# Attention output formed transposed from normalised P; mask added by VectorE out of PSUM, maximum subtracted by GpSimd

### Which function is being tuned?

```python
sim = jnp.einsum('bhwie,bhwje->bhwij', bq, bk2) * QK_SCALE      # 16 heads, windows of 32 queries x 64 keys
sim = jnp.where(mask, -jnp.finfo(sim.dtype).max, sim)
attn = jax.nn.softmax(sim, -1)
out = jnp.einsum('bhwij,bhwje->bhwie', attn, bv2)
...
out = out.transpose(0, 2, 1, 3).reshape(b, n, INNER)
return out @ Wo
```

### What was edited?

The mask is no longer accumulated into PSUM by two matmuls: VectorE adds it while it moves the scores from PSUM to SBUF, takes the row maximum from SBUF, and GpSimd subtracts it there (`less_max`). GpSimd also multiplies P by the inverse row sum (`p_norm`) ahead of the transpose of P. P times V is then computed with V as the stationary operand, so that the output comes out with the head dimension on the partitions; ScalarE copies it from `s_ps` to `ot`, and the transposes of the output and VectorE's division by the row sum are gone. Output rows hold other pairs of heads, so Wo is loaded by four DMAs in place of one. The orders of the pieces on all engines and the PSUM rings are new; residual, mean, variance and spread move one step later.

```diff
         for j in "012":
             sems("hid" + j, "gel" + j, "gat" + j)
 
 
 
-        PJ = [("vev0", 1), ("vev1", 1), ("sin_q0", 0), ("sin_q1", 0), ("sin_k0", 0), ("sin_k1", 0)]
-        TB = [("evO0", 2), ("evP1", 2), ("ev_q0", 1), ("evO1", 2),
-              ("ev_q1", 1), ("ev_k0", 1), ("ev_k1", 1), ("evP0", 1)]
-        SB = [("sub1", 2), ("on1", 2), ("sub0", 1), ("on0", 1)]
-        F6 = [("gat1", 3), ("res", 2), ("add2", 3)]
-        F7 = [("gat0", 3), ("gat2", 3), ("cen", 2), ("fsd", 2), ("norm", 2)]
+        PJ = [("sin_k1", 1), ("vev0", 1), ("vev1", 1), ("sin_q0", 0), ("sin_q1", 0), ("sin_k0", 0)]
+        TB = [("evP0", 2), ("evP1", 2), ("ev_q0", 1), ("ev_q1", 1), ("ev_k0", 1), ("ev_k1", 1)]
+        SB = [("msk1", 2), ("evO0", 2), ("evO1", 2), ("msk0", 1)]
+        F6 = [("add2", 4), ("gat1", 3), ("res", 2)]
+        F7 = [("cen", 3), ("fsd", 3), ("norm", 3), ("gat0", 3), ("gat2", 3)]
 
         def vacated(pe, u, banks, own):
 
...
+            def wo_rows(layer):
+
+                for v in range(2):
+                    for g in range(2):
+                        a = INNER + 512 * g
+                        sp.dma_start(wo_t[64 * g:64 * g + 64, 512 * v:512 * v + 512],
+                                     w_att[layer, 64 * v:64 * v + 64, a:a + 512]).then_inc(S["wo_in"], 16)
+
             def next_wo(layer):
 
                 sp.wait_ge(S["yp0"], BATCH * layer)
                 sp.wait_ge(S["yp1"], BATCH * layer)
-                sp.dma_start(wo_t[:, :], w_att[layer, :, INNER:2 * INNER]).then_inc(S["wo_in"], 16)
+                wo_rows(layer)
 
...
                 pe.wait_ge(S[f"ev_k{t}"], u.n + 1)
-                vacated(pe, u, SB, f"sub{t}")
-                for v in range(2):
-                    pe.matmul(s_ps[:, 512 * v:512 * v + 512], ident_b, rep(mask_b[t], 1, PAIRS), start=True, stop=False,
-                              skip_group_check=True)
+                vacated(pe, u, SB, f"msk{t}")
                 for c in range(PAIRS):
                     for w in range(4):
                         W = 4 * t + w
...
                                           qT[u.slot][p, c, 32 * W:32 * W + 32], kT[u.slot][p, c, 32 * W:32 * W + 64],
-                                          start=False, stop=(c == PAIRS - 1), skip_group_check=True)
+                                          start=True, stop=True, skip_group_check=True)
                 i.then_inc(S["sc"], 1)
 
             def turn_p(u, t):
 
...
@@ -664,31 +671,25 @@
                 pe.wait_ge(S[f"evP{t}"], u.n + 1)
                 if t == 0:
                     pe.wait_ge(S[f"v_in{u.slot}"], 256 * u.twos + 256)
-                vacated(pe, u, SB, f"on{t}")
-                for c in range(PAIRS):
...
-                            a = 512 * v + 64 * c
-                            i = pe.matmul(s_ps[32 * w:32 * w + 32, a:a + 64], pt[t][p, c, 32 * w:32 * w + 32],
-                                          vw[u.slot][p, 4 * t + w, 64 * c:64 * c + 64], start=True, stop=True,
-                                          skip_group_check=True)
+                            for g in range(2):
+                                p = slice(64 * v, 64 * v + 64)
+                                a = 64 * (c + 4 * g)
+                                o = 512 * v + 128 * c + 32 * w
+                                i = pe.matmul(s_ps[64 * g:64 * g + 64, o:o + 32], vw[u.slot][p, 4 * t + w, a:a + 64],
+                                              pt[t][p, c + 4 * g, 32 * w:32 * w + 32], start=True, stop=True,
+                                              skip_group_check=True)
                 i.then_inc(S["pv"], 1)
-
-            def turn_o(u, t):
-
-                pe.wait_ge(S[f"on{t}"], u.n + 1)
-                vacated(pe, u, TB, f"evO{t}")
-                for c in range(PAIRS):
-                    i = pe.transpose(t_ps[:, 128 * c:128 * c + 128], pr[t][:, 128 * c:128 * c + 128], ident)
-                i.then_inc(S["trO"], 1)
 
             def out_proj(u, t, first):
 
                 pe.wait_ge(S[f"evO{t}"], u.n + 1)
                 if first:
                     if u.b == 0:
-                        pe.wait_ge(S["wo_in"], 16 * u.layer + 16)
+                        pe.wait_ge(S["wo_in"], 64 * u.layer + 64)
...
                         part(u, *args)
 
                 run(scores, 2, 1)
+                run(project, 1, "k1")
+                run(out_proj, 3, 0, False)
+                run(down, 4)
+                run(mean, 3)
+                run(project, 1, "v0")
+                run(turn_p, 2, 0)
+                run(variance, 3)
+                run(project, 1, "v1")
+                run(spread, 3)
+                run(turn_p, 2, 1)
+                run(project, 0, "q0")
+                run(turn, 1, "q0")
                 run(hidden, 3, 0)
-                run(turn_o, 2, 0)
-                run(hidden, 3, 1)
-                run(project, 1, "v0")
-                run(hidden, 3, 2)
-                run(turn_p, 2, 1)
-                run(project, 1, "v1")
-                run(turn, 1, "q0")
-                run(attend, 2, 1)
-                run(project, 0, "q0")
-                run(turn_o, 2, 1)
-                run(out_proj, 2, 0, True)
+                run(attend, 2, 0)
                 run(turn, 1, "q1")
                 run(project, 0, "q1")
+                run(attend, 2, 1)
                 run(turn, 1, "k0")
-                run(out_proj, 2, 1, False)
+                run(hidden, 3, 2)
+                run(hidden, 3, 1)
                 run(scores, 1, 0)
+                run(project, 0, "k0")
                 run(turn, 1, "k1")
-                run(mean, 2)
-                run(project, 0, "k0")
-                run(down, 3)
-                run(turn_p, 1, 0)
-                run(variance, 2)
-                run(attend, 1, 0)
-                run(project, 0, "k1")
-                run(spread, 2)
+                run(out_proj, 2, 1, True)
 
             pe.wait_ge(S["pads"], 68)
...
 
-            def row_max(u, t):
+            def mask_add(u, t):
 
                 dve.wait_ge(S["sc"], 2 * u.n + t + 1)
-                nc.vector.tensor_reduce(mx[t], s_ps.rearrange("p (h j) -> p h j", j=2 * WINDOW), X, ALU.max)\
-                    .then_inc(S["mx"], 1)
-
-            def less_max(u, t):
-
-                dve.wait_ge(S["mx"], 2 * u.n + t + 1)
                 if u.earlier(1):
-                    dve.wait_ge(S["trO"], 2 * u.n + t - 1)
+                    dve.wait_ge(S["trP"], 2 * u.n + t - 1)
                 nc.vector.tensor_tensor(pr[t].rearrange("p (c v j) -> p v c j", c=PAIRS, v=2),
                                         s_ps.rearrange("p (v c j) -> p v c j", v=2, c=PAIRS),
-                                        rep(mx[t].rearrange("p (v c) -> p v c", v=2), 3, 2 * WINDOW), ALU.subtract)\
-                    .then_inc(S[f"sub{t}"], 1)
+                                        rep(rep(mask_b[t], 1, PAIRS), 1, 2), ALU.add).then_inc(S[f"msk{t}"], 1)
+
+            def row_max(u, t):
+
+                dve.wait_ge(S[f"msk{t}"], u.n + 1)
+                nc.vector.tensor_reduce(mx[t], pr[t].rearrange("p (h j) -> p h j", j=2 * WINDOW), X, ALU.max)\
+                    .then_inc(S["mx"], 1)
 
             def row_sum(u, t):
 
@@ -1036,16 +1034,9 @@
             def row_inv(u, t):
 
                 dve.wait_ge(S["sum"], 2 * u.n + t + 1)
+                if u.earlier(1):
+                    dve.wait_ge(S["pn"], 2 * u.n + t - 1)
                 nc.vector.reciprocal(rsi[t], rs[t]).then_inc(S["rcp"], 1)
-
-            def o_norm(u, t):
-
-                dve.wait_ge(S["pv"], 2 * u.n + t + 1)
-                dve.wait_ge(S["rcp"], 2 * u.n + t + 1)
-                nc.vector.tensor_tensor(pr[t].rearrange("p (c v n) -> p v c n", c=PAIRS, v=2),
-                                        s_ps.rearrange("p (v c n) -> p v c n", v=2, c=PAIRS),
-                                        rep(rsi[t].rearrange("p (c v) -> p v c", v=2), 3, DH), ALU.mult)\
-                    .then_inc(S[f"on{t}"], 1)
 
             def residual(u):
 
@@ -1098,40 +1089,38 @@
                     if u is not None:
                         part(u, *args)
 
-                run(o_norm, 2, 0)
+                run(sine, 1, "k0")
+                run(mask_add, 2, 1)
+                run(row_max, 2, 1)
+                run(row_sum, 2, 0)
+                run(residual, 3)
+                run(cosine, 1, "k1")
+                run(row_inv, 2, 0)
+                run(sine, 1, "k1")
+                run(norm_max, 1, "q")
+                run(centre, 3)
+                run(row_sum, 2, 1)
                 run(add_down, 4)
+                run(row_inv, 2, 1)
+                run(norm_inv, 1, "q")
+                run(rstd, 3)
+                run(norm2, 1, "k0")
                 run(normal, 3)
-                run(norm_max, 1, "q")
-                run(cosine, 1, "k1")
-                run(row_max, 2, 1)
-                run(sine, 1, "k1")
-                run(less_max, 2, 1)
```

(131 more changed lines are left out.)

### What did one profiled run look like?

One profiled execution on the slowest core, in us unless ns is written; L12 is line 12 of the kernel. 1 busy time (PEld: TensorE's weight loads), 2 busy tenths in 40 slices (PEclk: granted clock), 3 DMA queues, 4 the chain that ended last, 5 costly groups with the idle time before them and its releaser, 6 DMA issues.

```text
span 2253.0 us, 80220 instructions
## 1 busy us (share of the span) xinstructions
PE 1988.1 (88%) x34460; PEld 1571.8 (70%) x34460; DVE 1617.1 (72%) x2621; ACT 1660.7 (74%) x2430; POOL 911.5 (40%) x489
## 2 busy tenths in 40 slices
PE   6999997678989899898989999989899989899986
PEld 5465564457877777777777777777777777787775
DVE  2877784367777777787777778776778787777763
ACT  2488788357877777787777777777778777787774
POOL 1000000154546454454545464535554546454540
PEclk8999999789999999999999999999999999999998
DMA  3000000022313231333222232312232314232221
GB/s 141 1 1 1 0 0 1 5 63 51 72 37 100 52 82 38 72 76 71 65 59 55 65 80 67 77 38 69 70 87 47 72 38 100 53 76 47 64 63 29
DMA packets 68454, 123.18 MB, mean 55 GB/s; under 512 B 14800, under 2 KB 16720, under 8 KB 67600
## 3 DMA queue, kind: packets, MB, share of 16 engines
q1 hardware_dynamic: 68112, 118.19, 21.5%
HBM read 21.15 MB, written 2.62 MB: 11 GB/s over the span
## 4 chain that ended last, share of the span: by engine, by line
PE 64%; ACT 19%; issue 11%; DVE 5%; DMA 1%; SPq 0%; ACTq 0%; DVEq 0%
PE ps L632 8%; PE ps L694 8%; PE ps L673 6%; PE ps L649 6%; PE ps L620 6%; PE ps L621 4%; PE ps L624 4%; ACT arena L1322 4%; PE ps L683 4%; ACT L1322 3%; PE ps L500 2%; PE ps L731 2%; PE ps L659 2%; ACT arena L1329 2%; ACT arena L1316 2%
## 5 line engine op out<-in xcount | busy, mean ns | idle before, releaser
L1478 POOL TENSOR_TENSOR arena<-arena 128x1024 f32<-128x1024 f32 x192 | 455.2, 2372 | 435.0 <-DVE arena L987 435.0
L1485 POOL TENSOR_TENSOR arena<-arena 128x1024 f32<-128x1024 f32 x192 | 361.6, 1903 | 394.7 <-DVE arena L1012 394.7
L975 DVE TENSOR_TENSOR arena<-ps,tab 128x1024 f32<-128x1024 f32 x192 | 234.3, 1220 | 154.9 <-ACT arena L1290 144.9
L1316 ACT ACTIVATE arena<-ps 128x1024 f32<-128x1024 f32 x192 | 196.3, 1022 | 167.5 <-PE ps L632 167.5
L620 PE MATMUL ps<-w_hi,x_hi 128*128 128x512 f32 x576 | 271.0, 470 | 36.3 <-DVE arena L987 22.6
L1290 ACT ACTIVATE arena<-ps 128x1024 f32<-128x1024 f32 x192 | 195.7, 1019 | 133.0 <-PE ps L624 133.0
L621 PE MATMUL ps<-w_lo,x_hi 128*128 128x512 f32 x576 | 234.5, 407 | 1.4 <-issue 1.4
L987 DVE TENSOR_TENSOR arena<-ps,tab 128x1024 f32<-128x1024 f32 x192 | 233.2, 1214 | 0.0
L995 DVE TENSOR_REDUCE arena<-arena 128x16 f32<-128x1024 f32 x192 | 228.1, 1209 | 0.0
L1045 DVE TENSOR_TENSOR arena<-ps,arena 128x1024 f32<-128x1024 f32 x96 | 117.5, 1224 | 144.3 <-PE ps L673 144.3
L632 PE MATMUL ps<-consts,arena 128*128 128x128 f32 x1536 | 205.6, 277 | 5.1 <-issue 3.9
(11 more groups left out here) (133 smaller groups left out, 3997.6 us busy)
## 6 DMA issues: line engine op xcount, KB each, us to landing
arena<-arena SPq DMA_DIRECT2D x672, 128.0 KB
arena<-arena SPq DMA_DIRECT2D x96, 64.0 KB
arena<-w_qk SPq DMA_DIRECT2D x10, 512.0 KB, 3.7
arena<-w_att SPq DMA_DIRECT2D x6, 512.0 KB, 3.8
wo<-w_att SPq DMA_DIRECT2D x6, 512.0 KB, 4.6
w<-w_ffn SPq DMA_DIRECT2D x6, 341.0 KB, 3.0
tables<-arena SPq DMA_DIRECT2D x1, 1536.0 KB, 5.1
tab<-tables SPq DMA_DIRECT2D x6, 256.0 KB, 2.7
```

The lines of the kernel that those rows point to most:

```text
L975: nc.vector.tensor_tensor(rotated[f].rearrange("p (h d) -> p h d", d=DH), p_ps.rearrange("p (h d) -> p h d", d=DH), rep(tab[u.layer % 2][: ...
L1316: nc.scalar.activation(dst, t_ps.rearrange("p (c t) -> p c t", c=PAIRS), ACT.Copy)\
L1478: nc.gpsimd.tensor_tensor(rotated[f], rotated[f], sines[int(f[1])], ALU.add).then_inc(S["add_" + f], 1)
L1485: nc.gpsimd.tensor_tensor(r, r, rep(ninv[f], 2, DH), ALU.mult).then_inc(S["scl_" + f], 1)
```

### How long did it take before?

| | |
|---|---|
| time of the profiled execution | 2254.83 us, span 2253.0 us |
| mean granted TensorE clock | 0.966 of full speed |
| TensorE matmul busy | 1988.1 us (88%) |
| ScalarE busy | 1660.7 us (74%) |
| VectorE busy | 1617.1 us (72%) |
| GpSimd busy | 911.5 us (40%) |
| chain that ended last | PE 64%, ACT 19%, issue 11%, DVE 5%, DMA 1% |

### What happened to the run time?

Run time went down by 4.3%.

The kernel after takes 2160.4 us (median of 4 runs, 2153.3 to 2164.33) against 2254.74 us before (4 runs): a ratio of 0.9572, 95% interval 0.9536 to 0.9609. That is 94 us less. The mean granted TensorE clock hardly differs (0.966 before, 0.961 after), so the clock is not the cause.

The account below looks back on a forecast made before the run. It took TensorE as the bound: 3.4 us off each 36.4 us step, 48 x 3.4 = 163 us off 2257, gives 2094; with some 25 us kept back it predicted 2120 us, 8 times in 10 between 2050 and 2215.

Parts of the forecast that it names:

- TensorE sets the step: In the layers the kernel is bound by TensorE, busy 723.86 of 800 us, 32.9 of each 36.4 us step.
- The price of the work taken away: TensorE loses mask matmuls (0.59 us) and eight output transposes (1.09 us), each twice a step: 3.4 us a step, 163 us.
- P times V taken as equal: P times V on TensorE: 64 matmuls to a half, half the moving columns, half as many tiles at a time; no change.
- TensorE's waits: TensorE's waits stay as they are in the 33.0 us step; some 25 us kept back for projection buffer and V loads.
- GpSimd off the path: GpSimd gains four passes of about 1.9 us, at 26 of a 33 us step: not the bound, latency covered.
- The rival: GpSimd's and VectorE's passes slow each other, TensorE waits over 4 us more a step, about 2290 us; slower: 0.11.
- VectorE's one pass less for each half: VectorE loses the division, one pass of 1.22 us per half, about 2.4 us a step.
- ScalarE's three loads fewer: ScalarE's new order needs three table loads a step instead of six, at 1.28 us each: 3.8 us less.
- the two terms of TensorE: Mask matmuls and output transposes gone, 3.4 us a step; P times V taken as equal.
- the 25 us kept back: Some 25 us held back for stalls of the single projection buffer and for V as stationary operand, with twice the columns.

### Why was the prediction right, and where it was off?

The main cause of the gain is that TensorE has less to do. It held the pipelined steps before (busy 32.9 of 36.4 us), the change takes two mask matmuls and eight transposes of the output from each half unit, and TensorE's busy time fell from 1988.1 to 1911.7 us: 76 of the 94 us. The other 17 or so are less waiting. With only that work taken out of the kernel before, in its old order, the time fell to 2158.8 us (ratio 0.959); the whole change has 0.957. That the two are alike is in part chance: without the dearer P times V, that run takes more from TensorE (124 us of busy time), and loses 27 us of it to waits. With the same work put back as repeats into the kernel after, the time rose from 2160.4 to 2227.6 us.

**TensorE sets the step: held.** From the first unit to the last a step went from 36.4 to 34.4 us, and TensorE's busy time in it fell by 1.7 of these 2 us.

**The price of the work taken away: too high.** The prediction had 3.4 us a step, 163 us in all, from the length of a run of matmuls between its first start and its last end. The next run starts before that end: from start to next start eight output transposes take 0.87 us and the mask 0.53, 2.8 us a step or 134 us. Taken out of the kernel before, the work brought TensorE's busy time down by 124 us.

**P times V taken as equal: this step failed.** The prediction said that half the moving columns would make up for half as many tiles at a time, and only held back a few us for loading twice the columns. A half took 2.07 us in place of 1.48, 48 x 2 x 0.59 = 57 us of TensorE's time in all. With both terms put right the sum is 134 - 57 = 77 us off, some 2180 us, and not 2094. With the old form of P times V put back, the kernel after took 2135.6 us, so the net price is 17 to 25 us; the busy time that came free (49 us) was in part replaced by stops of TensorE inside the run (28.0 to 51.4 us). Weight loads of P times V in the kernel before and then after (count, busy us, mean ns):

```profile
L673 PEld LDWEIGHTS ps<-arena 64*32 64x32 f32 x12288 | 130.2, 106 | 63.8 <-issue 37.9 <-ACT arena L1329 26.0
```

```profile
L682 PEld LDWEIGHTS ps<-arena 64*64 64x64 f32 x12288 | 196.1, 137 | 63.2 <-issue 63.2
```

The Trainium skill, page "TensorE: Matmul & The Clock Gate", section "LDWEIGHTS (loading the stationary operand)", says that a load's time goes by its columns and not by its rows. The trace agrees as to the direction: rows are equal, columns doubled, and the load grew by 31 ns.

**TensorE's waits: they fell, where some were expected to come.** The prediction kept back some 25 us for stalls of the projection buffer and for the loading of V. The wait for that buffer did grow, from 22.6 to 34.2 us, and one that the prediction did not have came up, 36.9 us of the down projection for the residual. But the transposes of P, which had waited 46.7 us for the exponential, now have 3.1 us of idle time ahead of them, and P times V waits 1.4 us for its copy in place of 21.5. In sum TensorE waits and stops 17 us less. In the kernel before without the mask and the output transposes on TensorE, in the old order, the wait for the projection buffer was 95.3 us. How much of the difference the order, VectorE's shorter list, the three table loads and the later residual each bring was not tried one by one.

**GpSimd off the path: half right.** Its four passes cost 1.90 us each as estimated and it is busy 25.2 us of a step of 31.9, but the normalisation of P stands in the chain once a step. With both new passes cut to two of sixteen heads the kernel took 2129.8 us, 23 to 31 us less. The rival, in which GpSimd's and VectorE's passes slow each other and push the time above that of before, did not come about, though one tiny pass of VectorE was slowed (below). VectorE's one pass less for each half was put at 2.4 us a step; its busy time fell by 1.9 (1277.1 to 1189.4 us over 47 steps).

**ScalarE's three loads fewer: counted rightly, and worth little by themselves.** With three loads fewer and nothing else, the kernel before took 2228.3 us against 2245.3 beside it (ratio 0.9945); added to the cut of the mask and the output transposes, three loads fewer took the ratio from 0.959 to 0.954. What the prediction did not see is that the new lists lean on the saving: with three loads put back next to the exponential and ahead of k's square root, the kernel after took 2318 us, above the kernel before; in one lump later in the list, 2212.9 us. The Trainium skill, page "ScalarE: Activation LUTs", section "What ACT_TABLE_LOAD costs", gives about 1283 ns for a load and about 2.66 us for a switch with its drain. The 1283 ns are in every row here; the drain is not: the activation ahead of one load that was put back ended at 1410.90 us, the load began at 1410.91, and its activation at 1412.21.

The forecast of 2120 us (2050 to 2215) was 40 us too low. The direction and the main mechanism were right. That it was no further off is in part luck: the two terms of TensorE were 86 us too large together, and the 25 us kept back and the 17 us of less waiting went the other way.

### What carries over to other kernels?

When TensorE is busy over 90% of a steady step, price every piece of its work that changes shape, by time for the whole run of matmuls; equal counts of columns do not mean equal time (1.48 against 2.07 us here). Price a run that goes away from its start to the start of the next run, not to its own end (0.87 against 1.04 us for eight transposes). In a pipeline of in-order lists, a saving on one engine is worth its time only if the buffers and lists around it let it through: 124 us less of TensorE's busy time were worth 95 us in the old order. Judge a latency or a table load by what stands behind it in the list: three loads a step were worth 12 to 17, 52 or 157 us. And compare TensorE's busy time for equal work before all of a slowdown is put down to waits: 53 of these 157 us were matmuls at a lower granted clock (0.938 against 0.961).

### What did the runs show of the hardware?

Within runs of 128 small matmuls TensorE stops, for 1.2 to 1.5 us on average, although nothing in the profile holds it. Timeline of the kernel after:

```profile
1684.09 1.28 PE L656 MATMUL ps<-arena 64*32 64x64 f32 x104
1686.94 0.43 PE L656 MATMUL ps<-arena 64*32 64x64 f32 x24 [1.57 <-issue]
```

In the scores and P times V these stops add up to 75 us in the kernel before (47.3 + 28.1, 51 stops), to 67 us in the kernel after (39.4 + 28.0, 54 stops) and to 90 us (38.9 + 51.4, 62 stops) when P times V is put back in its shorter form in the kernel after. With the mask and the output transposes taken out of the kernel before, where TensorE waits more for other engines, they are 43 us (22.0 + 20.7, 35 stops). They come in long runs of short instructions, more where those run shorter and fewer where TensorE waits more elsewhere, which would fit a supply of instructions that can't keep up; no run here shows that it is this, and it stays open.

A tiny pass of VectorE can be held up by GpSimd. The clamp of the norms (128x32, SBUF to SBUF; durations are min/median/max in ns), before and then after:

```profile
L1004 DVE TENSOR_SCALAR arena<-arena x96: 122/175/2101, 449.0 to 2186.2; 128x32 f32<-128x32 f32 x96
```

```profile
L1003 DVE TENSOR_SCALAR arena<-arena x96: 166/1023/1903, 456.6 to 2086.4; 128x32 f32<-128x32 f32 x96
```

The median went from 175 to 1023 ns. GpSimd's busy share went from 40 to 59%, but the share is not the cause by itself: with GpSimd's new passes cut to two heads it is 46%, and the median is still 877 ns. What the clamp runs beside in the new order is the other candidate; that was not tried alone. One of them in the timeline of the kernel after:

```profile
1426.57 3.77 POOL L1474 TENSOR_TENSOR arena<-arena 128x1024 f32<-128x1024 f32 x2
...
1428.63 1.73 DVE L1003 TENSOR_SCALAR arena<-arena 128x32 f32<-128x32 f32 x1 [0.45 <-issue]
```

It ends at 1430.36, just when GpSimd's pair of passes, the scaling, ends (1430.34). The Trainium skill, page "SBUF — State Buffer", section "SBUF: two separate sides", says that VectorE and GpSimd share a pair of ports as an exclusive lock: a GpSimd operation and certain VectorE operations block each other, and the one that starts first holds the pair for its whole instruction. This row agrees. VectorE's large passes of 128x1024 did not grow (1220 and 1224 ns in both kernels).
